# A third operand set for the attention heads, with parts moved one step earlier, and the values product in two runs per step

## What was changed

There are three sets of operands (`SETS`) and two copies of `qk_hi` and of `qk_lo`. `move_parts(n)` waits for the scores of pair n-3 in place of n-2. ScalarE writes both high parts of pair n+2 ahead of the exponentials of pair n. The values product of pair n-1 is computed in two runs per step (query blocks 0 to 5, then 6 and 7) in place of three (0 to 4, 5 and 6, then 7). For space, the probabilities of odd pairs lie in `h`, `ln` and a tail of the arena, and several other tiles have new addresses. GpSimd sets the ones of the values first and then fills three sets in place of two.

```diff
+SETS = 3
-POOL_CONSTS = 13
+POOL_CONSTS = 15
...
             def move_parts(n):
...
-                if n >= B:
-                    sp.wait_ge(scores_done, (n - B) * NS + NS)
...
+                if n >= SETS:
+                    sp.wait_ge(scores_done, (n - SETS) * NS + NS)
...
-            for i in range(2):
-
-                first = 4 * i + 5
-                pool.wait_ge(pool_const, first)
+            for b in range(B):
+                for first in (0, VW + DK):
+                    pool.memset(v_all[:, b * TB:(b + 1) * TB, :, first:first + 2], 1.0).then_inc(pool_const, 1)
+            for i in range(SETS):
+
+                pool.wait_ge(pool_const, 2 * i + 9)
                 fill(query_lm[i], slice(DK, P), zero, L).then_inc(pool_const, 1)
                 fill(key_h1[i], slice(DK, P), zero, L).then_inc(pool_const, 1)
-                pool.wait_ge(pool_const, first + 2)
+                pool.wait_ge(pool_const, 2 * i + 11)
                 for at in MAX_AT:
                     fill(key_h1[i], slice(at, at + QT), minus_one, L).then_inc(ones_ready, 1)
...
             def exp_head(n):
 
+                if n + 2 < HEADS:
+                    for c in range(2):
+                        high_parts(n + 2, c)
                 for c, (half, i, first, width) in enumerate(s_chunks):
...
-                    act.activation(p_t[n % 2][:, s_first[c]:s_first[c] + width], st[c % 2][:, before:before + width], ACT.Exp, scale=DK ** -0.5).then_inc(probs_ready, 1)
-                    if c < 2 and n + 2 < HEADS:
-                        high_parts(n + 2, c)
+                    act.activation(probs(n, c), st[c % 2][:, before:before + width], ACT.Exp, scale=DK ** -0.5).then_inc(probs_ready, 1)
...
                 scores(n, 3)
-                weighed(0, 5)
+                weighed(0, 6)
...
                 scores(n, 9)
-                weighed(5, 7)
                 rows(8)
...
                 rows(11)
-                weighed(7, TB)
+                weighed(6, TB)
```

More of the change, by code:

```diff
@@ L122, in tower @@
         rstd = sb("rstd", [P, NT])
-        ARENA = 22528
+        ARENA = 18464
         arena = sb("arena", [P, ARENA])
@@ L135, in part, with probs @@
             return view
[L138 to L152, removed]
+        arena_r = sb("arena_r", [P, 4 * SETS * L], F32R)
+        p_even = part(0, s_first[NS])
+        idle_h, idle_ln = h[:].rearrange("p t d -> p (t d)"), ln[:].rearrange("p t d -> p (t d)")
+        p_tail = part(4608, s_first[NS] - s_first[9])
+        def probs(n, c, first=0, width=None):
+            at = s_first[c] + first
+            width = s_chunks[c][3] if width is None else width
+            if n % 2 == 0:
+                return p_even[:, at:at + width]
+            if c < 5:
+                return idle_h[:, at:at + width]
+            if c < 9:
+                return idle_ln[:, at - s_first[5]:at - s_first[5] + width]
+            return p_tail[:, at - s_first[9]:at - s_first[9] + width]
+        v_all = part(10016, NT, H // 2, 2 * VW)
+        mask_w = part(9088, HALF)
+        masked_rows = part(5376, HALF)
+        query_hh, query_lm, key_hl, key_h1 = ([arena_r[:, L * (SETS * k + i):L * (SETS * k + i + 1)] for i in range(SETS)] for k in range(4))
+        o_t = [part(at, HALF) for at in (5376, 9088)]
         tok_sel = part(0, B * L)
@@ L174, in tower @@
         b_heads = sb("b_heads", [P, H])
-        qk_hi = sb("qk_hi", [P, L], F32R)
-        qk_lo = part(18688, L).bitcast(F32R)
+        qk_hi = [part(5888 + L * i, L).bitcast(F32R) for i in range(2)]
+        qk_lo = [sb("qk_lo", [P, L], F32R)[:], part(7936, L).bitcast(F32R)]
         max_cols = [sb(f"max_cols{i}", [P, MAX_AT[i] + QT]) for i in range(2)]
@@ L195, in tower @@
         acc_f = part(17048, FT, D)
-        moe_t = part(18200, FT * P)
-        wsel_t = part(19352, FT * P, rows=slice(0, E))
+        moe_t = part(2048, FT * P)
+        wsel_t = part(3200, FT * P, rows=slice(0, E))
         of = part(0, B, RES, D)
@@ L205, in tower @@
         hid_g = [part(4096 * i, FC, L) for i in range(2)]
-        acc_g = part(18464, TB, D)
+        acc_g = part(8192, TB, D)
         fwd_single = sb("fwd_single", [P, 258])
@@ L279, in tower @@
         qk_lo_ready = sem("qk_lo_ready")
-        rows_moved = [sem("rows_moved0"), sem("rows_moved1")]
-        scores_moved = [sem("scores_moved0"), sem("scores_moved1")]
+        rows_moved = [sem(f"rows_moved{i}") for i in range(SETS)]
+        scores_moved = [sem(f"scores_moved{i}") for i in range(SETS)]
         w_v_split = sem("w_v_split")
@@ L410, in move_parts @@
             def move_parts(n):
-                b = n % B
+                to, staged = n % SETS, n % 2
                 low, high = slice(0, DK), slice(DK, P)
                 sp.wait_ge(qk_hi_ready, 2 * n + 2)
-                if n >= B:
-                    sp.wait_ge(scores_done, (n - B) * NS + NS)
[L417 to L420, removed]
+                if n >= SETS:
+                    sp.wait_ge(scores_done, (n - SETS) * NS + NS)
+                sp.dma_start(query_hh[to][low, :].bitcast(F32), qk_hi[staged][low, :].bitcast(F32)).then_inc(rows_moved[to], 16)
+                sp.dma_start(query_hh[to][high, :].bitcast(F32), qk_hi[staged][low, :].bitcast(F32)).then_inc(rows_moved[to], 16)
+                sp.dma_start(key_hl[to][low, :].bitcast(F32), qk_hi[staged][high, :].bitcast(F32)).then_inc(rows_moved[to], 16)
                 sp.wait_ge(qk_lo_ready, 2 * n + 2)
-                sp.dma_start(key_hl[b][high, :].bitcast(F32), qk_lo[high, :].bitcast(F32)).then_inc(rows_moved[b], 16)
-                sp.dma_start(query_lm[b][low, :].bitcast(F32), qk_lo[low, :].bitcast(F32)).then_inc(scores_moved[b], 16)
+                sp.dma_start(key_hl[to][high, :].bitcast(F32), qk_lo[staged][high, :].bitcast(F32)).then_inc(rows_moved[to], 16)
+                sp.dma_start(key_h1[to][low, :].bitcast(F32), qk_hi[staged][high, :].bitcast(F32)).then_inc(scores_moved[to], 16)
+                sp.dma_start(query_lm[to][low, :].bitcast(F32), qk_lo[staged][low, :].bitcast(F32)).then_inc(scores_moved[to], 16)
             def load_head(hd):
@@ L507, in _ @@
                 pool.wait_ge(ones_ready, 2 * i + 2)
-                for first in (0, VW + DK):
-                    pool.memset(v_all[:, i * TB:(i + 1) * TB, :, first:first + 2], 1.0).then_inc(pool_const, 1)
             pool.wait_ge(pool_const, POOL_CONSTS)
@@ L541, in mask_probs @@
                 for c in diagonal:
-                    block = p_t[n % 2][:, s_first[c]:s_first[c] + P]
+                    block = probs(n, c, 0, P)
                     pool.wait_ge(probs_ready, n * NS + c + 1)
@@ L646, in high_parts @@
                 act.wait_ge(qk_done, n * 2 + c + 1)
[L647 to L650, removed]
+                if n >= 2 and c == 0:
+                    act.wait_ge(rows_moved[(n - 2) % SETS], ((n - 2) // SETS + 1) * 64)
+                    act.wait_ge(scores_moved[(n - 2) % SETS], ((n - 2) // SETS + 1) * 32)
+                act.activation(qk_hi[n % 2][:, cols], pj[c][:], ACT.Identity, bias=b_heads[:, n // B:n // B + 1]).then_inc(qk_hi_ready, 1)
             def exp_head(n):
+                if n + 2 < HEADS:
+                    for c in range(2):
+                        high_parts(n + 2, c)
                 for c, (half, i, first, width) in enumerate(s_chunks):
+                    if c == 0 and n == 1:
+                        act.wait_ge(base_ready, 2)
                     if c == 0 and n >= 2:
@@ L800, in low_parts @@
                 dve.wait_ge(qk_hi_ready, n * 2 + c + 1)
[L801 to L804, removed]
+                if n >= 2 and c == 0:
+                    dve.wait_ge(rows_moved[(n - 2) % SETS], ((n - 2) // SETS + 1) * 64)
+                    dve.wait_ge(scores_moved[(n - 2) % SETS], ((n - 2) // SETS + 1) * 32)
+                dve.scalar_tensor_tensor(out=qk_lo[n % 2][:, cols], in0=pj[c][:], scalar=b_heads[:, n // B:n // B + 1], in1=qk_hi[n % 2][:, cols], op0=ALU.add, op1=ALU.subtract).then_inc(qk_lo_ready, 1)
             def maxima(n, first, end):
@@ L830, in max_rows @@
                 dve.wait_ge(max_turned[half], n + 1)
-                to = query_lm[n % B][at, HALF * half:HALF * (half + 1)].rearrange("p (t q) -> p t q", q=P)
+                to = query_lm[n % SETS][at, HALF * half:HALF * (half + 1)].rearrange("p (t q) -> p t q", q=P)
                 diagonal = ident[at, at].unsqueeze(2).broadcast_to([QT, QT, P])
@@ L1140, in score_rows @@
             def score_rows(n, m):
-                b = n % B
+                b = n % SETS
                 j, c, width = m_chunks[m]
                 if m == 0:
-                    pe.wait_ge(rows_moved[b], (n // B + 1) * 64)
+                    pe.wait_ge(rows_moved[b], (n // SETS + 1) * 64)
                 if m == 0 and n:
@@ L1168, in scores @@
                     pe.wait_ge(max_row_ready[0], n + 1)
-                    pe.wait_ge(scores_moved[b], (n // B + 1) * 32)
```

(5 more changed lines are left out.)

## The program it belongs to

```python
def _L0_attn_ref(x, W_in, b_in, W_out, b_out):
    ...
    qkv = x @ W_in + b_in
    qkv = qkv.reshape(B, L, H, 3 * Dk)
    q, k, v = jnp.split(qkv, 3, axis=-1)
    attn = jnp.einsum('bihd,bjhd->bijh', q, k) * scale
    mask = jnp.tril(jnp.ones((L, L), dtype=x.dtype))[None, :, :, None]
    attn = attn * mask - NEG * (1.0 - mask)
    attn = jax.nn.softmax(attn, axis=2)
    res = jnp.einsum('bijh,bjhd->bihd', attn, v)
    res = res.reshape(B, L, H * Dk)
    res = res @ W_out + b_out
    return res + x
...
    h = _L0_tok_ref(x, L0_tok_emb_table, L0_tok_proj_w, L0_tok_proj_b)
    h = h + _L0_attn_ref(_layernorm(h, axis=-1), L0_attn_W_in, L0_attn_b_in, L0_attn_W_out, L0_attn_b_out)
    h = h + _L0_ffn_ref(_layernorm(h, axis=-1), ...)
    h = h + _L1_attn_ref(_layernorm(h, axis=-1))
    h = h + _L1_ffn_ref(_layernorm(h, axis=-1), ...)
```

## The kernel as it stood

| what | before |
|---|---|
| median of 3 runs (lowest to highest) | 774.04 us (772.01 to 776.1) |
| profiled execution, its span | 773.8 us, 772.0 us |
| granted clock, mean over the span | 0.917 |
| PE, PEld busy | 639.4 us (83%), 528.5 us (68%) |
| DVE, ACT, POOL busy | 325.8, 262.8, 142.7 us |
| chain that ended last, DMA arena_r<-arena | 9% of the span |
| PE waits for DMA arena_r<-arena ahead of L1151 | 70.5 us in 14 waits, longest 5.7 us |
| L1192, the values product | 2304 matmuls, 77.8 us busy |

### Its profile

One profiled execution on the slowest core, in us unless ns is written; L12 is line 12 of the kernel. 1 busy time (PEld: TensorE's weight loads), 2 busy tenths in 40 slices (PEclk: granted clock), 3 DMA queues, 4 the chain that ended last, 5 costly groups with the idle time before them and its releaser, 6 DMA issues.

```text
span 772.0 us, 14281 instructions
## 1 busy us (share of the span) xinstructions
PE 639.4 (83%) x5525; PEld 528.5 (68%) x5525; DVE 325.8 (42%) x1026; ACT 262.8 (34%) x490; POOL 142.7 (18%) x226
## 2 busy tenths in 40 slices
PE   4677877767887677778789787999998599999997
PEld 2554665545665555556579676898887489999997
DVE  2655544444554444455424673221227853222222
ACT  2353333222333222233334332444420444433331
POOL 9721111101111110111130151111210210111210
PEclk9897988989898898998899988999999799999999
DMA  6163223333222333322400000001000000001010
GB/s 186 32 159 71 52 53 76 87 82 86 60 50 60 83 87 82 82 64 45 113 16 1 1 1 29 27 27 55 28 28 28 0 1 1 28 29 54 27 41 28
DMA packets 26986, 39.82 MB, mean 52 GB/s; under 512 B 5081, under 2 KB 18145, under 8 KB 26882
## 3 DMA queue, kind: packets, MB, share of 16 engines
q1 hardware_dynamic: 26932, 39.07, 20.4%
HBM read 12.84 MB, written 1.05 MB: 18 GB/s over the span
## 4 chain that ended last, share of the span: by engine, by line
PE 68%; DMA 9%; DVE 8%; SPq 5%; POOL 4%; ACT 2%; issue 2%; DVEq 0%; ACTq 0%; POOLq 0%
PE bank L1335 16%; DMA arena_r<-arena 9%; PE bank L1192 8%; PE bank L1096 7%; PE bank L1177 7%; PE bank L1097 6%; PE bank L1098 6%; PE bank L1151 5%; PE bank L1178 5%; PE bank L1474 3%; SPq L420 2%; POOL arena_r L490 2%; SPq L419 1%; DVE ln L779 1%; SPq L418 1%
## 5 line engine op out<-in xcount | busy, mean ns | idle before, releaser
L659 ACT ACTIVATE arena<-bank 128x512 f32<-128x512 f32 x192 | 92.8, 493 | 237.3 <-PE bank L1178 229.8
L1335 PE MATMUL bank<-w,arena 128*128 128x128 f32 (+1 forms) x1088 | 144.8, 278 | 5.0 <-DVE arena L973 4.2
L1335 PEld LDWEIGHTS bank<-w,arena 128*128 128x128 f32 (+1 forms) x1088 | 135.9, 187 | 18.1 <-DVE arena L973 4.9
L1151 PE MATMUL bank<-arena_r 128*128 128x512 f32 (+1 forms) x192 | 80.9, 422 | 76.9 <-DMA arena_r<-arena 70.5
L819 DVE CUSTOM_DVE_ANT_0 arena<-bank,arena 128x128 f32<-128x128 f32 (+3 forms) x128 | 62.8, 490 | 132.6 <-PE bank L1151 123.4
L1151 PEld LDWEIGHTS bank<-arena_r 128*128 128x128 f32 x192 | 40.9, 214 | 98.2 <-DMA arena_r<-arena 76.3
L544 POOL TENSOR_SCALAR_AFFINE_SELECT arena<-arena 128x128 f32<-128x128 f32 x128 | 37.0, 292 | 308.7 <-ACT arena L659 307.9
L1177 PE MATMUL bank<-arena_r 128*128 128x512 f32 x192 | 85.1, 444 | 2.4 <-ACT arena L659 2.2
L1192 PEld LDWEIGHTS bank<-arena 128*64 128x64 f32 x2304 | 71.5, 138 | 11.3 <-issue 10.0
L1192 PE MATMUL bank<-arena 128*64 128x66 f32 x2304 | 77.8, 225 | 1.4 <-DVE arena L846 1.4
L704 ACT ACTIVATE arena<-bank,b 128x512 f32<-128x512 f32 (+2 forms) x96 | 51.5, 545 | 74.9 <-PE bank L1098 74.9
(11 more groups left out here) (190 smaller groups left out, 950.4 us busy)
## 6 DMA issues: line engine op xcount, KB each, us to landing
arena_r<-qk_hi SPq DMA_DIRECT2D x64, 256.0 KB, 4.3
arena_r<-arena SPq DMA_DIRECT2D x32, 256.0 KB, 4.9
w<-in_w_f SPq DMA_DIRECT2D x16, 256.0 KB, 2.8
w<-in_w_g SPq DMA_DIRECT2D x16, 256.0 KB, 2.9
inverse<-in_inverse SPq DMA_DIRECT2D x1, 896.0 KB
fwd_pair<-in_fwd_pair SPq DMA_DIRECT2D x1, 768.0 KB
w_head<-in_w_qk SPq DMA_DIRECT2D x8, 64.0 KB, 3.7
hidden<-h SPq DMA_DIRECT2D x1, 512.0 KB, 3.2
```

The lines of the kernel that those rows point to most:

```text
L659: act.activation(p_t[n % 2][:, s_first[c]:s_first[c] + width], st[c % 2][:, before:before + width], ACT.Exp, scale=DK ** -0.5).then_inc(pr ...
L1151: pe.matmul(sm[m % 2][:, 0:cols], query_hh[b][:, P * j:P * (j + 1)], key_hl[b][:, HALF * c:HALF * c + cols], start=True, stop=True).then_i ...
L1335: mm = pe.matmul(bank[2 + k % RING[layer]][0:rows, 0:D], hid[:, c, P * t:P * t + rows], w2[i][:, c, :], start=(c == 0), stop=(c == FC - 1))
```

## Expected

Bound by TensorE and, at a step's end, the moved parts. 4.7 + 2 - 0.4 + 0.5 = 6.8 us a step, about 95 us over 14 steps; 774 - 95 + 3 + 7.6 gives about 690 us, range 677 to 708 us.

## On the chip

Faster: a run takes 11.0% less time than it did.

| what | before | after |
|---|---|---|
| median (lowest to highest) | 773.02 us (770.14 to 776.1, 4 runs) | 688.02 us (687.16 to 689.21, 4 runs) |
| span of the profiled execution | 772.0 us | 686.4 us |
| granted clock, mean over the span | 0.917 | 0.964 |
| PE busy | 639.4 us (83%) | 603.6 us (88%) |
| DVE, ACT, POOL busy | 325.8, 262.8, 142.7 us | 328.4, 267.6, 150.5 us |

The ratio is 0.8901, with a 95% interval of 0.8862 to 0.894: 85 us less. Nearly all of it lies in the attention.

What follows compares the result with a forecast made beforehand.

Steps and rivals of the forecast that it cites:

- The wait leaves the path: At each step's end, TensorE's idle wait of about 4.7 us for the transfers goes, hidden behind other work.
- The low clock: After each wait the clock is down, 0.51 for 3.5 us; most of that slow stretch goes, saving 2 us a step.
- The wait that takes its place: Before the row product, TensorE waits instead for the last row of maxima, costing about 0.4 us a step.
- Two values runs: Joining the values runs moves the mid-step run to where TensorE waits for the maxima, saving about 0.5 us a step.
- The third fill: At the kernel's start, GpSimd's fill of the third set adds 7.6 us, in full on the path.
- The rival: Moves still land late, held by queue or parts in the same step; only the fill is left, about 782 us; slower 0.02.

## Review

### Why the prediction was right, and where one term was not

The main cause of the 85 us is that the transfers of queries and keys start about 12 us earlier in a step, so that TensorE no longer waits for them ahead of the row product, the first product of scores by rows in the next step. Before, they could only be issued after the last scores of the step, and TensorE stood still for 70.5 us in 14 waits; after, it has none. With that one condition put back in the changed kernel, and all else kept, it took 745.9 us in place of 688.0: 57.9 us, of which 42.7 us are waits for the transfers. Whether the earlier start needs the second copies of the parts as well as the third set was not tested.

- **The wait leaves the path: right.** The prediction had set 8 us of transfer against over 10 us of other work. In the trace after, the fourth transfer is issued at 213.48 us and its product runs at 225.01 us. The 4.7 us that it took for a step were slightly low; the mean of the 14 waits is 70.5/14 = 5.0 us.
- **The low clock, put at 2 us a step: the term that was mis-sized.** Before, the clock was 0.51 for 3.5 us behind a wait (1.2 GHz, against 1.00 or 2.4 GHz later in the step). After it is 0.99 over the whole attention. But with TensorE kept busy through the wait in the kernel before and nothing else changed, the clock was up behind 13 of 14 waits and the kernel took 756.1 us in place of 774.2: 1.2 us a step. The faster matmuls ran into an exponential that stood on ScalarE behind a high part of the next pair's queries and keys. The Trainium skill, page "TensorE: Matmul & The Clock Gate", section "Part 1: The HAM clock gate (the "warmup" mystery)", describes two clock levels, low when the engine has been idle and full once it is busy. The trace agrees in the levels: 0.50 to 0.51 behind the waits, 1.00 later in the step.
- **ScalarE's order was left out of the sum.** With only that order undone, the high parts behind the first two exponentials again, the changed kernel took 695.0 us: 0.5 us a step. Clock and order together give 1.7 us a step, near the 2 us that the prediction had put on the clock alone. So the sum came out by luck in this place: one term was too large by about what was missing beside it.
- **The wait that takes its place, put at 0.4 us: right in kind, half as much again in size.** The row product waits for the last row of maxima; the trace after has 0.62 us.
- **Two values runs, put at 0.5 us a step: right.** With three runs again the kernel took 694.2 us, 0.4 us a step. In that kernel VectorE sits without rows for 1.91 us during the run in mid-step. With two runs, VectorE finishes a step's maxima while TensorE still works on the last run.
- **The third fill, put at 7.6 us, in full on the path: right.** With the fill moved behind the start the kernel took 679.7 us in place of 688.0, 8.3 us less.
- **What the prediction had not seen:** the order in which the six transfers are issued. The change issues one that the row product doesn't need behind the last that it needs. With that alone changed in the kernel before, it took 751.6 us in place of 773.3, 21.7 us less, and the waits fell from 70.5 to 49.5 us. The prediction's sum didn't need it, because the earlier start takes the whole wait away. It matters for reading the parts: the single undoings, 57.9 + 7.0 + 6.1 - 8.3 = 62.7 us, stay 22 us below the total, about what the order gives on its own. And the 774.2 us of before, less 21.7 for the order, 7.0 for ScalarE's order and 6.1 for the runs, with 8.3 for the fill, is 747.7 us, where the changed kernel with late transfers took 745.9.

A step fell from 22.57 to 15.89 us in the mean, 6.7 us, where the prediction had 6.8. Its 690 us stand against 688.0. The rival, transfers that still land late and a time of 782 us, didn't come about. Even with late transfers the changed kernel was faster than before, at 745.9 us, for the sake of the issue order, ScalarE's order and the runs.

### What to carry to other kernels

When a transfer between two stages is the last thing to land, ask first what it waits for before it may be issued. Here it was the reuse of its destination, and a third set of buffers took 70.5 us of waits away; where there is no room for one, issuing what the next product needs ahead of what it doesn't gave 21.7 us for a move of one line. A gap on TensorE here cost its length and then some microseconds at half the clock, but count only that part of the second which no other engine would hold, 1.2 us a step in this kernel; and look where the constants of a new buffer are filled, since moving 7.6 us of it from the head of the kernel to a gap behind it gave 8.3 us back.

### What the runs showed of the hardware

- A transfer of this kind (256 KB listed) landed 4.9 us after its issue whether it was the fourth or the fifth of its batch: 4.94 us before, 4.92 us with the order changed, though the DMA share was 1.00 in the wait. The queue spent 0.46 to 1.3 us on issuing each of those ahead of it; with one of them put behind it, the time from the first issue to the row product fell from 8.16 to 6.82 us. The Trainium skill, page "DMA: Bandwidth & Descriptors", section "Rules for kernel authors", advises to issue a transfer early and wait for it late; the trace agrees, with 70.5 us of waits turned into none.
- GpSimd took as long to fill 4 partitions as 64: 3.85 us for two fills of 4x1024, 3.74 us for two of 64x1024. So the number of partitions did not set the price of such a fill here. The Trainium skill, page "GPSIMD Engine Reference", section "Elementwise — side-by-side cycle accounting", gives 4497 ns for a tensor_tensor of 2048 elements; the sum of 128x2048 here took 4.55 us, and so agrees.
- The clock fell behind shorter gaps too: with the issue order changed the waits were 3.4 to 4.1 us long, and the 4.4 us behind each of the 14 had a mean granted clock of 0.50 to 0.66. With late transfers in the changed kernel they were 2.6 to 3.9 us long; behind 12 it was 0.50 to 0.66, and behind two, of 2.90 and 2.93 us, it stayed at 1.00.
